# Last quantised MLP of a two-layer model: ternary weights made elsewhere, the search for the quantile reshaped, one fused pass

**Profile.** One profiled execution on the slowest core, in us unless ns is written; L12 is line 12 of the kernel. 1 busy time (PEld: TensorE's weight loads), 2 busy tenths in 40 slices (PEclk: granted clock), 3 DMA queues, 4 the chain that ended last, 5 costly groups with the idle time before them and its releaser, 6 DMA issues. The chain is left out here.

```text
span 2659.9 us, 32490 instructions
## 1 busy us (share of the span) xinstructions
PE 2036.7 (77%) x10241; PEld 1306.7 (49%) x10254; DVE 1940.1 (73%) x3534; ACT 1384.2 (52%) x2434; POOL 1268.6 (48%) x1171
## 2 busy tenths in 40 slices
PE   4888887888888873876899988698798999553551
PEld 1333333333333323773666666587676676432451
DVE  3899999999999996557988784566554464644658
ACT  4777776777777741223555553243353453234662
POOL 3899999999999993007655550100011111100001
PEclk7999999999999997787999998798799999755995
DMA  3444444444444431001000000100000000000000
GB/s 117 145 143 145 143 159 143 143 160 144 143 146 153 143 111 40 24 1 43 1 1 1 14 1 1 50 1 0 9 9 1 9 8 1 1 0 0 1 0 16
DMA packets 44247, 157.90 MB, mean 59 GB/s; under 512 B 3520, under 2 KB 5312, under 8 KB 43840
## 3 DMA queue, kind: packets, MB, share of 16 engines
q1 hardware_dynamic: 44096, 156.07, 17.4%
HBM read 153.96 MB, written 2.10 MB: 59 GB/s over the span
## 5 line engine op out<-in xcount | busy, mean ns | idle before, releaser
L581 POOL TENSOR_TENSOR m_hc<-m_h,m_rows 128x512 f32<-128x512 f32 x512 | 650.9, 1293 | 37.9 <-DVE m_h L524 26.0
L635 PE MATMUL m_ps<-m_hc,ident 128*128 128x512 f32 x1024 | 542.0, 638 | 85.2 <-POOL m_hc L581 68.4
L524 DVE TENSOR_TENSOR_SCAN m_h<-m_dA,m_ps 128x512 f32<-128x512 f32 x336 | 398.0, 1201 | 38.8 <-PE m_ps L651 34.7
L635 PEld LDWEIGHTS m_ps<-m_hc,ident 128*128 128x128 f32 x1024 | 182.5, 200 | 338.4 <-POOL m_hc L581 215.1
L601 ACT ACTIVATE m_dA<-m_dt,m_A 128x508 f32<-128x508 f32 x336 | 236.0, 714 | 72.9 <-DVE m_h L524 71.0
L571 POOL TENSOR_TENSOR m_dBu<-m_dtu,m_rows 128x512 f32<-128x512 f32 x176 | 230.9, 1312 | 2.8 <-POOLq L79 2.8
L524 DVE TENSOR_TENSOR_SCAN m_h<-m_ps,m_dBu 128x512 f32<-128x512 f32 x176 | 213.4, 1212 | 0.5 <-POOL m_dBu L571 0.4
L1902 PE MATMUL q_ps<-q_junk,q_bits 128*128 128x256 bf16 x800 | 120.2, 310 | 118.9 <-DVE q_junk L1937 118.9
L512 DVE TENSOR_TENSOR m_ps<-m_ps,m_rows 128x512 f32<-128x512 f32 x256 | 178.4, 697 | 16.4 <-PEq L79 3.9
L1177 POOL TENSOR_TENSOR cross_nullpart<-cross_prob,cross_nv 128x260 f32<-128x260 f32 x64 | 40.3, 629 | 307.5 <-DVE cross_osb L835 176.9
L844 DVE TENSOR_REDUCE cross_mx<-cross_ps 128x4 f32<-128x512 f32 x96 | 65.9, 687 | 127.6 <-PE cross_ps L764 127.4
(11 more groups left out here) (344 smaller groups left out, 4759.7 us busy)
## 6 DMA issues: line engine op xcount, KB each, us to landing
m_rows<-m_rows_dram SPq DMA_DIRECT2D x128, 1024.0 KB, 5.3
cross_ctq<-in_ctx SPq DMA_DIRECT2D x8, 512.0 KB, 4.2
w_W<-in_c_w SPq DMA_DIRECT2D x1, 3072.0 KB, 9.6
m_taps<-in_mamba_taps SPq DMA_DIRECT2D x4, 512.0 KB, 7.7
m_Wp<-in_mamba_w SPq DMA_DIRECT2D x4, 443.0 KB, 6.5
f_Wq<-in_f_w SPq DMA_DIRECT2D x2, 768.0 KB, 8.0
f_Wr<-in_f_w SPq DMA_DIRECT2D x2, 580.0 KB, 6.0
X<-in_x SPq DMA_DIRECT2D x1, 1024.0 KB, 4.7
```

The lines of the kernel that those rows point to most:

```text
L524: dve.tensor_tensor_scan(h[:, g % H_SLOTS, :], decay_of(g), term_of(g), 0.0, ALU.mult, ALU.add).then_inc(q["scan_done"], 1)
L581: pool.tensor_tensor(hc[:, g % 6, :], h[:, g % H_SLOTS, :], row_of(g, 1), ALU.mult).then_inc(q["hc_done"], 1)
L635: pe.matmul(ps[:, g % MC, :], ident[:, :], hc[:, g % 6, :], start=(i < MC), stop=(i >= NK - MC)).then_inc(q["acc_done"], 1)
```

**Old kernel.**

- measured time, median of 3: 2,663.63 us (2,661.0 to 2,663.63)
- profiled execution, its own time: 2,661.7 us
- span of the profile: 2,659.9 us
- mean granted TensorE clock: 0.89
- busy: TensorE / VectorE / ScalarE / GpSimd: 77% / 73% / 52% / 48%
- last phase, from its first memset to the end of the span: 2,307 to 2,660 us

**Computes.**

```python
def _quant_act_int8(x):
    amax = jnp.maximum(jnp.quantile(jnp.abs(x), 1.0 - 0.005), 1e-5)
    s = 127 / amax
    return jnp.clip(jnp.round(x * s), -128, 127) / s
def _quant_w_ternary(w):
    gamma = jnp.mean(jnp.abs(w)) + 1e-5
    return jnp.clip(jnp.round(w / gamma), -1.0, 1.0) * gamma
def _qlinear(x, w):
    return jnp.einsum('btd,hd->bth', _quant_act_int8(x), _quant_w_ternary(w))
h = _layernorm(x, ln_g, ln_b)
h = jax.nn.gelu(_qlinear(h, w1), approximate=False)     # 128 -> 512
x = _layernorm(x + _qlinear(h, w2))                     # 512 -> 128
```

**Patch.**

- The ternary weights are made by VectorE and GpSimd during the first quad of the last cross attention, in the storage of `R`; the opening block of the last phase and its barrier go, and constants are set by GpSimd.
- The counting round of each search goes: the total of the last candidate that lay above the limit is kept under way.
- Columns are shared anew: first search 512 + 768 for VectorE and TensorE in two pieces (before 1,280 in one) and 768 for ScalarE; second search 768 + 3 x 1,536 (before 2 x 2,560), and 2,816 for ScalarE (before 3,072).
- The pass for the next value uses one fused operation where there were a maximum and a reduction.
- The upper halves are cut out quad by quad, as the values come; quantising, product and Gelu go by quads, with Gelu's table loaded at the end of the first search; the last quantising pass goes to ScalarE, in a new order of the last stage.

```diff
+class Ternary:
+    def __init__(self, weights, R):
+        self.W = weights.W
+        flat = R[:, :, :].rearrange("p b c -> p (b c)")
+        self.scaled = flat[:, 0:2 * QH]
+        self.wb = flat[:, 2 * QH:3 * QH].bitcast(BF16).rearrange("p (w n) -> p w n", w=2)
+        self.part, self.gam, self.rgam = (flat[:, 3 * QH + 2 * i:3 * QH + 2 * i + 2] for i in range(3))
+    def sums(self, dve):
+        for w in range(2):
+            last = dve.tensor_reduce(self.part[:, w:w + 1], self.W[:, w * QH:(w + 1) * QH], AX.X, ALU.add, apply_absolute_value=True)
+        return last
+    def mean(self, dve, chain):
+        chain.link(dve.tensor_scalar(self.gam, self.gam, 1.0 / (QH * C), 1e-5, ALU.mult, ALU.add))
+        return dve.reciprocal(self.rgam, self.gam)
+    def rounded(self, dve, chain, w):
+        t = self.scaled[:, w * QH:(w + 1) * QH]
+        chain.link(dve.tensor_scalar(t, self.W[:, w * QH:(w + 1) * QH], self.rgam[:, w:w + 1], MAGIC, ALU.mult, ALU.add))
+        chain.link(dve.tensor_scalar(t, t, MAGIC + 1.0, MAGIC - 1.0, ALU.min, ALU.max))
+        return dve.tensor_scalar(self.wb[:, w, :], t, -MAGIC, None, ALU.add)
...
+                            if not before and h == 4:
+                                pool.wait_ge(q["sums_ready"], 1)
+                                pool.partition_all_reduce(d["ternary"].gam, d["ternary"].part, P, bass.bass_isa.ReduceOp.add).then_inc(q["sums_added"], 1)
...
+                    def weights_rounded(h):
+                        if h == 3:
+                            d["ternary"].sums(dve).then_inc(q["sums_ready"], 1)
+                        if h == 8:
+                            dve.wait_ge(q["sums_added"], 1)
+                            ch.link(d["ternary"].mean(dve, ch))
+                        if h in (9, 11):
+                            ch.link(d["ternary"].rounded(dve, ch, (h - 9) // 2))
                     def others(h):
+                        if kind == "cross1" and not before:
+                            weights_rounded(h)
...
-def abs_quantile(nc, k, s, tag, a, n, buf, small, ones, ps):
+def abs_quantile(nc, k, s, tag, a, n, buf, small, ones, ps, parts, table=None):
 
 
...
+    NM = sum(parts)
...
@@ -1896,10 +1936,10 @@
         @block.tensor
         def _(pe):
             for i in range(rounds):
-                for c in range(NM // W):
-                    if c * W % PIECE == 0:
-                        pe.wait_ge(q["masked"], pieces * i + c * W // PIECE + 1)
-                    pe.matmul(ranks, ones["bit"][:, :], flags[:, c * W:(c + 1) * W], start=(c == 0), stop=False)
+                for j, (at, width) in enumerate(zip(starts, parts)):
+                    pe.wait_ge(q["masked"], len(parts) * i + j + 1)
+                    for c in range(at, at + width, W):
+                        pe.matmul(ranks, ones["bit"][:, :], flags[:, c:c + W], start=(c == 0), stop=False)
                 pe.wait_ge(q["signs_counted"], i + 1)
                 pe.matmul(ranks[:, 0:1], ones["half"][:, :], small["signs"][:, :], start=False, stop=True).then_inc(q["summed"], 1)
             pe.wait_ge(q["counted"], 1)
...
@@ -1923,6 +1963,8 @@
                     magnitude(c + 1)
                 act.wait_ge(q["above_ready"], c + 1)
                 act.activation(flags[:, c * CW:(c + 1) * CW], buf["m"][:, c % 2, 0:CW], ACT.Sign, accum_out=base[:, c:c + 1]).then_inc(q["above_counted"], 1)
+            if table is not None:
+                act.activation(small["warm"][:, :], small["warm"][:, :], table)
         @block.vector
         def _(dve):
@@ -1932,8 +1974,8 @@
             def total_of(values, scale):
-                for c in range(pieces):
-                    at = slice(c * PIECE, (c + 1) * PIECE)
+                for at, width in zip(starts, parts):
+                    at = slice(at, at + width)
                     dve.tensor_scalar(flags[:, at], values[:, at], scale, cand[:, 0:1], ALU.mult, ALU.is_lt).then_inc(q["masked"], 1)
                 done[0] += 1
@@ -1941,26 +1983,32 @@
                 dve.wait_ge(q["summed"], done[0])
                 ch.link(dve.tensor_reduce(total, ranks, AX.X, ALU.add))
-            def descend(values, bits, limit):
+            def remember(limit):
+                ch.link(dve.tensor_scalar(small["mask"][:, :], total, limit, None, ALU.is_gt))
+                ch.link(dve.copy_predicated(upto[:, :], small["mask"][:, :], total))
+            def descend(values, bits, limit, remembering):
                 cd.link(dve.memset(cand[:, :], 1.0 - 2.0 ** -bits))
                 for r, (_, scale) in enumerate(rounds_of(values, bits)):
                     total_of(values, scale)
                     ch.link(dve.tensor_scalar(pre[:, :], cand[:, :], 2.0 if r else 1.0, -0.5 if r < bits - 1 else -1.0, ALU.mult, ALU.add))
+                    if remembering and r:
+                        remember(limit)
                     summed()
                     link = cd.link if r < bits - 1 else ch.link
                     link(dve.scalar_tensor_tensor(cand[:, :], total, limit, pre[:, :], ALU.is_le, ALU.add))
-            ch.link(dve.tensor_scalar(hi, halves[:, :, 1], 0x7FFF, None, ALU.bitwise_and))
-            descend(hi, 15, float(low) - HALF)
-            cd.link(dve.tensor_scalar(cand[:, :], cand[:, :], 1.0, None, ALU.add))
-            total_of(hi, 1.0)
-            ch.link(dve.tensor_scalar(pre[:, :], cand[:, :], -0.5, None, ALU.add))
+                if remembering:
+                    remember(limit)
+            ch.link(dve.memset(upto[:, :], P * n - HALF))
+            descend(hi, 15, float(low) - HALF, True)
+            ch.link(dve.tensor_scalar(pre[:, :], cand[:, :], 0.5, None, ALU.add))
             ch.link(dve.tensor_copy(small["word"][:, 1:2], pre[:, :]))
             ch.link(dve.scalar_tensor_tensor(lo, hi, pre[:, 0:1], halves[:, :, 0], ALU.is_equal, ALU.mult))
-            summed()
-            ch.link(dve.tensor_scalar(rank[:, :], total, -1.0, float(low + P * n) - 2 * HALF, ALU.mult, ALU.add))
-            descend(lo, 16, rank[:, 0:1])
+            ch.link(dve.tensor_scalar(rank[:, :], upto[:, :], -1.0, float(low + P * n) - 2 * HALF, ALU.mult, ALU.add))
+            descend(lo, 16, rank[:, 0:1], False)
             ch.link(dve.tensor_scalar(cand[:, :], cand[:, :], 0.5, None, ALU.add))
             ch.link(dve.tensor_copy(small["word"][:, 0:1], cand[:, :]))
             v = small["word"][:, :].bitcast(F32)
@@ -1972,8 +2020,7 @@
                     dve.wait_ge(q["above_counted"], c - 1)
                 dve.tensor_scalar(m, t, v, BIG, ALU.is_le, ALU.mult).then_inc(q["above_ready"], 1)
                 dve.wait_ge(q["above_ready"], c + 1)
-                ch.link(dve.tensor_tensor(t, t, m, ALU.max))
-                dve.tensor_reduce(lower[:, c:c + 1], t, AX.X, ALU.min).then_inc(q["magnitude_used"], 1)
+                dve.tensor_tensor_reduce(t, t, m, 1.0, BIG, ALU.add, ALU.min, lower[:, c:c + 1]).then_inc(q["magnitude_used"], 1)
             dve.wait_ge(q["magnitude_used"], chunks)
             ch.link(dve.tensor_reduce(step[:, :], lower[:, 0:chunks], AX.X, ALU.min))
             dve.tensor_scalar(step[:, :], step[:, :], -1.0, None, ALU.mult).then_inc(q["least_ready"], 1)
@@ -2003,43 +2050,39 @@
     return [(values, 2.0 ** -min(bits - 1, bits - r)) for r in range(bits)]
 
...
-                pe.wait_ge(q["absum_ready"], 3)
-                pe.matmul(ps[:, 0, 0:2], onesf[:, :], gam[:, :], start=True, stop=True).then_inc(q["absum_done"], 1)
...
-                    t = wt[:, w * QH:(w + 1) * QH]
-                    ch.link(dve.tensor_scalar(t, W[:, w * QH:(w + 1) * QH], rgam[:, w:w + 1], MAGIC, ALU.mult, ALU.add))
-                    ch.link(dve.tensor_scalar(t, t, MAGIC + 1.0, MAGIC - 1.0, ALU.min, ALU.max))
-                    ch.link(dve.tensor_scalar(wb[:, w, :], t, -MAGIC, None, ALU.add))
-        s.barrier()
...
             @block.vector
             def _(dve):
                 ch = Chain(dve, q["dve_step"])
@@ -2086,14 +2102,27 @@
                     ln_apply(dve, [X[:, n * QB + b, :] for b in range(QB)], [xq[:, n, b, :] for b in range(QB)],
                              mv[:, n * QB:(n + 1) * QB], rstd[:, n * QB:(n + 1) * QB]).then_inc(q["xq_ready"], 1)
+                def upper(n):
+                    dve.wait_ge(q["hT_ready"], n + 1)
+                    dve.tensor_scalar(buf["hi"][:, n * QT:(n + 1) * QT], magnitude_halves(hT[:, n, :]), 0x7FFF, None, ALU.bitwise_and).then_inc(q["hi_ready"], 1)
                 for n in range(NQ):
                     ln_stats(dve, ch, [X[:, n * QB + b, :] for b in range(QB)], stats[:, n * QB:(n + 1) * QB], mv[:, n * QB:(n + 1) * QB], q["mv_ready"])
                     if n >= 1:
                         apply(n - 1)
+                    if n >= 3:
+                        upper(n - 3)
                 apply(NQ - 1)
+                for n in range(NQ - 3, NQ):
+                    upper(n)
             @block.gpsimd
             def _(pool):
```

(108 more changed lines are left out.)

**Effect.** Change in run time: -1.6%.

The changed kernel takes 2,620.76 us (2,619.43 to 2,620.94, 4 runs) where the kernel before takes 2,663.45 us (2,661.0 to 2,663.63): 42.7 us less, a ratio of 0.9841 with a 95% interval of 0.9828 to 0.9853. The profiled execution has a span of 2,619.2 us, 40.7 us less than before.

What follows compares the result with a forecast made beforehand. The last MLP's chain of small steps between VectorE, TensorE and ScalarE, with barriers, was taken as the bound; 6.6 - 1.5 + 6 + 3 + 3 + 11 + 7.5 + 6 + 1 = 42.6 us saved, so 2,621 us, between 2,609 and 2,634.

Steps and rivals of the forecast that it cites:

- The pass for the next value: Both searches: one of two 2.29 us operations goes on each of five blocks, 11 us saved.
- the fused one costs as much as both: Rival in the pass for the next value: 11 us lost, 2,632 us in all; no chance of its own given.
- a small first piece: TensorE starts earlier: first search 0.2 us a round, 6 us; second search, by shifted shares, 0.1 us a round, 3 us.
- The counting rounds: Both searches: dropping them saves only 3 us together, bookkeeping paid, since they overlapped the making of the low halves.
- All three together: Searches: first search's rounds 6 us, second search's rounds 3 us, counting rounds 3 us.
- Between the searches: Gelu starts some 3 us earlier, table loaded ahead; 4.43 us upper-halves pass runs under Gelu: 7.5 us saved.
- The opening block: Start of the last phase, first memset to first statistics: removing it saves 6.6 us.
- The price in the cross attention: First quad of last cross attention: about 4.5 us of VectorE weight work, mostly in waits for scores, charged 1.5 us.
- The last stage: End of the last phase: third 1.23 us pass leaves VectorE four times and the order wastes less, 6 us saved.
- The case against: Second search: smaller pieces halve TensorE's clock, some 2.1 us a round, 65 us, 2,686 us; chance of slower overall 0.04.
- the upper halves of the first search: Ahead of the first search: the upper halves give 1 us.

**Why the prediction was right, and where its steps missed.**

**The main cause.** The time fell by 42.7 us because the last phase is one chain of short steps, and the change shortens it at places that hardly overlap. By the stages of the two profiles: 11.8 us in the searches, 11.6 us in the pass for the next value, 7.6 us between the searches, 6.6 us for the opening block, 6.6 us in the last stage, 0.7 us ahead of the first search; 0.4 us is given back in the cross attention. That is 44.3 us by the stages (ratio of the times 0.9841, 0.9828 to 0.9853). Each part done alone shows its own saving in its stage: 11.6 us for the fused pass, 13.5 for the searches, 8.5 for the stages ahead of the searches, 6.3 for the moved weights and 6.6 for the last stage. By the times, in the same order, they save 0.43%, 0.42%, 0.15%, 0.14% and 0.22%, 1.36% in sum with a half-width of 0.29% (the root of the summed squares), and the whole change 1.59%: the times agree with parts that add, but are too wide to show it alone. One part falls short: the stages ahead of the searches, alone, save 1.3 to 6.4 us by the interval of the times and 8.5 us by their own length.

**The pass for the next value.** The prediction took one of two operations of 2.29 us away on each of five blocks and held it possible that the fused one costs as much as both. With nothing else changed, the fused operation took 2.29 us a block, plus 0.08 us for reading the accumulator, and a block fell from 5.84 to 3.53 us. In the whole change that is 11.55 us; 11 were forecast, where five times 2.29 us is 11.45. ScalarE's two passes take 3.7 us a block by then (2,577.25 to 2,580.96 us in the changed kernel), more than VectorE's 3.5, but ScalarE is a block ahead, and four blocks end before that is used up.

**The searches.** The step was that TensorE can begin on a small first piece. In the first search the first matmul starts 0.41 us after the mask instead of 0.61, and a round takes 2.64 us instead of 2.83 to 2.85 (2.70 instead of 2.90 in the second descent): 0.2 us, as forecast. In the second search the step was under-sized: 0.1 us a round was forecast and 0.16 us measured (4.02 instead of 4.18 us). TensorE's sums end last in both kernels: 3.31 us after the mask begins before and 3.15 us now, since the first matmul starts after 0.48 us instead of 0.95 and the matmuls then take 2.67 us instead of 2.36. ScalarE's share ends just ahead of them both times, after 2.96 and 2.73 us. The counting rounds were forecast at 3 us and gave some 2: from the last round of one descent to the first of the next it is 6.15 us instead of 7.02 in the first search and 14.30 instead of 15.90 in the second, 2.5 us less, of which the shorter rounds are 0.4. Some 1.2 us were lost again where the second round of the second search met the lower clock (5.23 us instead of 4.02). All three together were forecast at 12 us and gave 11.8.

**Between the searches.** Here quantising by quads was to let Gelu start 3 us earlier, with the 4.43 us pass for the upper halves running under Gelu, 7.5 us in all. Gelu starts 2.3 us after the stage begins instead of 6 us, with its table loaded beside VectorE's last steps of the first search: the load took 1.28 us, off the path. The Trainium skill ("ScalarE activation tables: per-element evaluation and per-set limits", What a function is on this engine) puts a change between two sets of functions at one load of 1,283 ns; the trace agrees. The upper halves keep up with Gelu, and the stage lost 7.6 us where 7.5 was forecast. The sum put at nothing that part of it might be lost later: with these stages by quads, alone or with the rest of the change, the second round of the second search ran largely at the lower clock (3.63 and 3.88 us of matmuls instead of 2.36 and 2.67), and with these stages undone in the changed kernel the first descent took 63.2 instead of 64.9 us. That is 1.7 us. Whether the stages cause it is open. Each of the eight profiles has two descents of the second search. In the two kernels with these stages by quads three of four have such a slow second round, in the six others, which do not have them, three of twelve. So part of it at least is chance between executions, and how the lone change of these stages came to save only some 3 us by the times is not shown.

**The ternary weights.** The opening block was forecast at 6.6 us and that is what went. The price in the cross attention was over-sized: 1.5 us forecast, 0.3 us measured with the weights moved alone (82.98 us for the quad against 82.65 to 82.69 in three profiles without), 0.4 us between the profiles before and after. Neither is above the spread of that quad, 82.65 to 86.52 us without the weights, and over the whole cross attention the kernel with the weights moved alone is the shortest of all (387.97 us; 388.47 to 389.33 us without them). So the price is too small for these profiles to show, and 0.3 us is an estimate.

**The last stage.** Forecast 6 us, measured 6.6 alone and in the whole change: from 33.9 to 27.3 us. One pass of 1.23 us a quad leaves VectorE (4.9 us). Most of the other 1.7 us is shorter idling: up to its last operation VectorE stood idle for 3.9 us of the stage before and for 2.5 us now. The kernel before (first two lines) waits twice for the reciprocal deviation that GpSimd makes, 1.48 us each, the first time with the last residual still behind it in its order; the changed kernel puts that residual ahead. It (last two lines) waits once for the first product, 1.56 us, and once for GpSimd, 0.47 us.

```profile
2651.29 1.11 DVE L119 TENSOR_SCALAR X<-X,q_mv,q_rstd 128x128 f32<-128x128 f32 x4 [1.48 <-POOL q_rstd L114]
2655.86 1.12 DVE L119 TENSOR_SCALAR X<-X,q_mv,q_rstd 128x128 f32<-128x128 f32 x4 [1.48 <-POOL q_rstd L114]
```

```profile
2598.64 0.75 DVE L2204 SCALAR_TENSOR_TENSOR X<-q_ps,q_sc,X 128x512 f32<-128x512 f32 x1 [1.56 <-PE q_ps L2244]
2615.12 1.11 DVE L119 TENSOR_SCALAR X<-X,q_mv,q_rstd 128x128 f32<-128x128 f32 x4 [0.47 <-POOL q_rstd L114]
```

**The case against.** The forecast named one way to lose: smaller pieces letting the clock fall in the second search, 65 us. It did not happen. In the changed kernel (columns: stretch, its length, PE, PEld, DVE, ACT, POOL busy, PEclk, DMA share, GB/s):

```profile
2432.00:2438.00 6.00, 4.88 (x23) 3.49 (x23) 2.37 (x8) 2.74 (x2) 0.00 (x0) 0.50 0.01 1
2438.00:2443.50 5.50, 3.99 (x23) 2.92 (x23) 3.26 (x10) 2.73 (x2) 0.00 (x0) 0.65 0.00 0
2443.50:2497.00 53.50, 35.84 (x299) 28.49 (x299) 40.01 (x122) 35.55 (x26) 0.00 (x0) 1.00 0.01 1
```

The granted clock is 0.50 (1.2 GHz) in the first round, rises in the second and stays at 1.00 (2.4 GHz) to the end of the descent. What the clock took was one more round in part at the lower level, 1.2 us, and not 2.1 us on every round.

**How near the number came.** 2,621 us were forecast and 2,620.8 measured. That is luck, closer than the steps deserve. The stages that the change touches gave 44.3 us where 42.6 were forecast: the weights cost 1.1 us less than charged, the pass for the next value and the last stage gave 0.6 us more each, the upper halves of the first search 0.3 us less and the searches 0.2 us less. Against that stand parts that the change does not touch, 3.6 us longer in the profiled execution. Such parts move by as much anyway: over the eight profiles the first quad of the cross attention took 82.65 to 86.96 us, with the same instructions but for the weights.

**What to carry to other kernels.**

Where a phase is one chain of short steps with a barrier between stages, add up the lengths that each stage loses in the timeline: here that forecast 42.6 us where the stages gave 44.3. Work moved into an earlier phase's waits can cost a fraction of its length, here some 0.3 us for an opening block of 6.6 us. In a loop of dependent rounds cut the first piece small, so that the next engine starts early (0.2 us a round here). Before a difference of a few microseconds is put down to a change, compare the granted clock and the length of stages that the change does not touch; here they differ by up to 4 us between executions.

**What the runs showed of the hardware.**

The point at which TensorE's clock rises differs between executions of the same instructions: the second search began with one round at the lower level in the kernel before and with more than two in a kernel with only the last stage changed (4.45, 4.45, 3.67, then 2.36 us for 20 matmuls). The Trainium skill ("TensorE: Matmul & The Clock Gate", Part 1) has the two levels, 1.2 and 2.4 GHz, and says that the point of the change varies from run to run; the rows agree that it varies, here by more than one round of 6.4 us.

A sum over partitions on GpSimd that the profile shows as 0.41 us stood alone in 12.8 us of GpSimd's time in the cross attention, 5.65 us ahead of it and 6.72 us behind it without another operation. At the end of a search a maximum over partitions, 0.38 us, showed no such delay: it began 0.14 us after its input was there (2,415.53 us in the changed kernel), but GpSimd had then done nothing else for 95.8 us. What fills the 12.8 us is not shown.
